# A GNN and mixture-of-experts block on one core: another order of work in the entry stage

## The chip, the cores and the metric

One Trainium2 chip, of which the kernel uses one core. TensorE (PE) multiplies matrices and writes PSUM; VectorE (DVE), ScalarE (ACT) and GpSimd (POOL) work elementwise, of which POOL also issues the gathers by index, and SyncE (SP) issues the plain DMAs. Each engine runs its own list of instructions in order and waits on semaphores. The metric is the device time of one execution in microseconds (us), lower is better.

## The reference, cut to what matters

```python
# x: 10000 x 512, src, dst: 2500 edges (dst sorted), W: 512 x 512, 16 routed experts of width 32, 2 shared
def gnn(x, edge_index, W, b):
    row, col = concat([src, arange(n)]), concat([dst, arange(n)])   # edges and self loops
    dis = rsqrt(segment_sum(ones, row))
    norm = dis[row] * dis[col]
    h = x @ W.T + b
    return relu(segment_sum(norm[:, None] * h[row], col))
x = x + gnn(layernorm(x), ...)
x = x + moe_ffn(layernorm(x))        # softmax gate, top 4 of 16 experts, plus the mean of 2 shared experts
```

The kernel sums the edges' normalised rows first (by destination node) and multiplies the sums by W afterwards, so W is needed only once the node tiles start.

## The kernel before, in words

Nodes are dealt as 125 partitions x 80; a tile g is 4 x 125 nodes, and G = 20 tiles make the **main part**, which runs from about 126 us to the end and keeps PE busy. Ahead of it lies the **entry**, on which the change works. It turns 2500 edges into a table of sums in HBM (`edge_sums`), from which each tile then gathers its rows:

- Indices are read and turned; "hot" matrices (a_src, a_dst, b_src, b_dst) say which partition and column a node has. PE turns a_src and a_dst into at_src and at_dst (`turn_at`, L1446), ACT copies them out of PSUM (`turn_evacuate`, L626). `look_degree` (L1469) and `deg_pick` (L992) look up the degree of each source.
- POOL gathers 20 blocks of 125 source rows (`gather_edges`, L493). Blocks go in three **superblocks** s = 0, 1, 2 of 6, 6 and 8 blocks (`SUPER`).
- For each superblock DVE takes the statistics (`edge_stats`, L1000, L1003) and forms `same` (L934): which edges share a destination, from `dst_bc`, all destinations broadcast to 125 partitions. ACT normalises a block (L641; L636 in superblock 0) and takes its high part (L648), DVE the low part (`edge_lo`, L1052; L1047 in superblock 0). PE sums with `same` as weights (`sum_here(s, i)`, L1518): row i needs 2(i + 1) matmuls of 125x512.
- Sums that began in an earlier superblock are gathered back from the table (`gather_prior(s)`, L505) and, in superblocks 1 and 2, added by a matmul with the identity (`sum_prior(s, i)`, L1526). ACT copies the result out of PSUM (`sum_out`, L652); SP writes it to the table in chunks (`write_sums`, L363, `SUM_CHUNKS`).
- `spread_last` (L1481), `edge_newest` (L958, L961) and `prior_pick` (L976 to L983) find the row of the table for each node or edge; `look_prior` (L1495) is the matmul between them.
- W is read by SP once the first six blocks are in; ACT sums its rows (L674), DVE forms `beta` (L1077, L1079), ACT adds it (L680), PE turns W (`turn_w`, L1531), ACT copies it to `wg_n` (L683), later casts `wg_hi` (L695), and DVE takes `wg_lo` (L1131). All this lies between superblocks 0 and 1, but for the last two.
- The edge norms of the self loops (`s_node`, L1124, L1126) come from `b_norm` (L1093) and 20 matmuls (L1562).

Then the first tiles: POOL computes the scale and shift of the layernorm (`ln1`, L529 to L570) and fetches the tile's rows of the table (`fetch`, L555); ACT scales (`scale1`, L709), DVE adds the fetched rows (`add_edges`, L1166), PE turns the result (L1583) and multiplies by W (L1609). DVE does some clearing (memsets) and w1_lo (L1146) just ahead of `add_edges(0)`. The order on every engine is written out by hand.

## Time and profile before

| | us |
|---|---|
| median of 3 runs | 947.95 (947.83 to 948.35) |
| the profiled execution | 948.56 |
| its span, from first to last instruction | 946.8 |
| TensorE busy | 891.8 (94%) |
| start of the first `add_edges` | 126.21 |

Times in the rows below are counted from the start of the span. Engine times are those of one profiled execution. A row's number after "us" is its busy time; "x6" says that six instructions of one kind are merged; a bracket says how long the engine stood idle ahead of it and what ended that.

### The profile page before, as it was taken

Reading aid. Unit: us, or ns where it says so; the run is one execution under the profiler, and the core shown is the slowest. Engines: PE = TensorE matmul, PEld = TensorE weight load, DVE = VectorE, ACT = ScalarE, POOL = GpSimd, SP = SyncE. Lnnn points to the kernel's source line nnn. Section 1 sums busy time; section 2 is a strip of 40 time slices with the busy share of each in tenths; the row PEclk is TensorE's granted clock in tenths of the full one; section 3 lists DMA queues with packets and bytes.
Section 4 is the critical chain, followed back from the end, with each engine's and each line's share of the span. In section 5 each row is a group of like instructions: output and inputs, shape, how many; then the busy total and the mean of one; then the engine's idle time right before and its main releaser. Section 6 shows DMA issues by size and latency. Waiting matters only on the chain.

```text
span 946.8 us, 12488 instructions
## 1 busy us (share of the span) xinstructions
PE 891.8 (94%) x4012; PEld 720.2 (76%) x4012; DVE 759.0 (80%) x1692; ACT 432.4 (46%) x733; POOL 361.8 (38%) x640
## 2 busy tenths in 40 slices
PE   5789568998999999999999999999999999999998
PEld 5567246876888888888888888888888888888876
DVE  8865758769898898988979888898888988877663
ACT  4556425544445444454444544445444454443431
POOL 8775575444242442424324244242442424110000
PEclk9879869999999999999999999999999999999999
DMA  4965440135453352533525345253352533421302
GB/s 125 244 108 153 155 109 7 29 81 137 86 148 108 82 152 68 145 104 85 152 68 149 89 99 151 68 150 89 98 152 66 151 94 92 105 60 58 88 11 77
DMA packets 74652, 99.23 MB, mean 105 GB/s; under 512 B 43831, under 2 KB 43831, under 8 KB 69587
## 3 DMA queue, kind: packets, MB, share of 16 engines
q1 hardware_dynamic: 49051, 89.01, 35.7%
q0 software_dynamic: 25536, 9.42, 5.1%
q8 instruction: 32, 0.52, 0.2%
q14 instruction: 33, 0.27, 0.1%
HBM read 54.80 MB, written 25.60 MB: 85 GB/s over the span
## 4 chain that ended last, share of the span: by engine, by line
PE 85%; DVE 9%; issue 3%; ACT 1%; SPq 1%; POOL 1%; DMA 0%; DVEq 0%; POOLq 0%; ACTq 0%
PE ps L1650 27%; PE ps L1688 22%; PE ps L1609 22%; PE ps L1681 4%; PE ps L1518 3%; PE ps L1707 2%; PE ps L1526 1%; SPq L390 1%; PE ps L1615 1%; PE ps L1696 1%; DVE z_tile L1166 1%; DVE e_stats L1000 1%; DVE blocks L1178 1%; PE ps L1583 1%; PE ps L1562 0%
## 5 line engine op out<-in xcount | busy, mean ns | idle before, releaser
L529 POOL TENSOR_TENSOR sc<-st 125x4 f32<-125x4 f32 x40 | 9.5, 237 | 357.1 <-DVE st L1157 188.3
L1688 PE MATMUL ps<-w_lo,h_hi 128*125 128x512 f32 x320 | 126.3, 395 | 0.0
L1688 PE MATMUL ps<-w_hi,h_hi 128*125 128x512 f32 x320 | 126.0, 394 | 0.0
L1688 PE MATMUL ps<-w_hi,h_lo 128*125 128x512 f32 x320 | 126.0, 394 | 0.0
L1650 PE MATMUL ps<-xT_hi,w_hi 128*128 128x500 f32 x380 | 108.2, 399 | 4.7 <-issue 3.0
L1225 DVE TENSOR_TENSOR x_tile<-ps,x_tile 125x512 f32<-125x512 f32 x80 | 54.3, 681 | 70.8 <-PE ps L1688 69.0
L555 POOL DMA_INDIRECT u_tile<-edge_sums,table_row x76 | 98.6, 1298 | 28.9 <-issue 21.6
L722 ACT ACTIVATE xn_tile<-x_tile,sc 125x512 f32<-125x512 f32 x80 | 58.7, 805 | 102.7 <-POOL sc L582 92.0
L759 ACT ACTIVATE h_hi<-hid 128x500 fp32r<-128x500 f32 x80 | 48.4, 625 | 122.0 <-DVE hid L1230 122.0
L1650 PE MATMUL ps<-xT_hi,w_lo 128*128 128x500 f32 x380 | 103.3, 394 | 0.0
L1650 PE MATMUL ps<-xT_lo,w_hi 128*128 128x500 f32 x380 | 102.1, 390 | 0.0
L1609 PE MATMUL ps<-wg_hi,zT_lo 128*125 128x512 f32 x320 | 98.5, 403 | 0.0
L1609 PE MATMUL ps<-wg_hi,zT_hi 128*125 128x512 f32 x320 | 88.9, 400 | 0.0
L1609 PE MATMUL ps<-wg_lo,zT_hi 128*125 128x512 f32 x320 | 87.5, 395 | 0.0
L1650 PEld LDWEIGHTS ps<-xT_hi,w_hi 128*128 128x128 f32 x380 | 70.8, 191 | 18.6 <-issue 3.4
L1650 PEld LDWEIGHTS ps<-xT_hi,w_lo 128*128 128x128 f32 x380 | 72.6, 191 | 15.5
L1650 PEld LDWEIGHTS ps<-xT_lo,w_hi 128*128 128x128 f32 x380 | 72.2, 190 | 14.9
L755 ACT ACTIVATE hid<-ps,b 128x500 f32<-128x500 f32 x80 | 53.7, 674 | 41.4 <-PE ps L1650 41.3
L1609 PEld LDWEIGHTS ps<-wg_lo,zT_hi 128*125 128x125 f32 x320 | 59.3, 185 | 15.2
L1688 PEld LDWEIGHTS ps<-w_hi,h_lo 128*125 128x125 f32 x320 | 59.3, 185 | 15.0
L1688 PEld LDWEIGHTS ps<-w_lo,h_hi 128*125 128x125 f32 x320 | 59.3, 185 | 14.9
L1609 PEld LDWEIGHTS ps<-wg_hi,zT_hi 128*125 128x125 f32 x320 | 59.5, 187 | 14.6
(242 smaller groups left out, 1810.9 us busy)
## 6 DMA issues: line engine op xcount, KB each, us to landing
xn_tile<-blocks SPq DMA_DIRECT2D x304, 64.0 KB, 2.0
x_tile<-in_x SPq DMA_DIRECT2D x20, 896.0 KB
z_tile<-blocks SPq DMA_DIRECT2D x272, 64.0 KB
out<-x_tile SPq DMA_DIRECT2D x19, 896.0 KB
x_tile<-in_x SPq DMA_DIRECT2D x20, 104.0 KB
edge_sums<-sums_a SPq DMA_DIRECT2D x3, 672.0 KB
out<-x_tile SPq DMA_DIRECT2D x19, 104.0 KB
edge_sums<-sums_b SPq DMA_DIRECT2D x2, 672.0 KB
```

The lines of the kernel that those rows point to most:

```text
L529: tt(t[0:P, 0, :], stats[0:P, :, 1], stats[0:P, :, 4], ALU.add).then_inc(done, 1)
L555: gp.indirect_dma_start(u_rows(g)[0:P, j, :], None, table, bass.IndirectOffsetOnAxis(table_row[0:P, g * J + j:g * J + j + 1], 0), bounds_c ...
L722: sc.activation(xn_tile[0:P, j, :], x_tile[slot][0:P, j, :], ACT.Identity, bias=sc2[0:P, 11, j:j + 1], scale=sc2[0:P, 9, j:j + 1]).then_in ...
L755: sc.activation(hid[:, m, :], ps[:, ffn1_bank(g, m), 0:GN], ACT.Gelu, bias=b1[:, m:m + 1]).then_inc(act_done, 1)
L759: sc.activation(h_hi[:, m, :], hid[:, m, :], ACT.Copy).then_inc(h_hi_ok, 1)
L1225: v.tensor_tensor(x_j, ps[0:P, ffn2_bank(g, j), :], x_j, ALU.add).then_inc(out_ready, 1)
L1518: op = t.matmul(ps[0:P, sum_bank(s, i), :], same[s][0:P, same_cols(s, i2, i)], rhs, start=i2 == 0 and not low, stop=s == 0 and i2 == i and ...
L1609: op = t.matmul(ps[0:P, GNN_BANK[j], :], lhs[:, j, c, 0:P], rhs[:, c, :], start=n == 0, stop=n == 3 * KC - 1)
L1650: op = t.matmul(ps[:, ffn1_bank(g, m), 0:GN], lhs[:, c, m, :], rhs[:, c].rearrange("p j q -> p (j q)"), start=n == 0, stop=n == 3 * KC - 1)
L1681: t.matmul(ps[0:P, ffn2_bank(g, j), :], lhs[:, MC, j * P:(j + 1) * P], rhs[:, MC, :], start=n == 0, stop=False)
L1688: op = t.matmul(ps[0:P, ffn2_bank(g, j), :], lhs[:, m, j * P:(j + 1) * P], rhs[:, m, :], start=False, stop=m == MC - 1 and n == 2)
L1707: t.matmul(ps[:, SPREAD[m % 2], 0:GN], expert_of[:, m, :], h_hi[:, MC, :], start=True, stop=True).then_inc(spread, 1)
```

## The change

Five things are done differently in the entry, and nothing in the main part.

1. SP reads W and its bias first (in place of the broadcast read of the destinations). ACT sums W's rows, adds beta and copies the turned W back into `wn`, all ahead of superblock 0; PE turns W ahead of the first `sum_here`.
2. `dst_bc` is made on PE by 20 matmuls of a column of the identity, broadcast, with the index rows (`spread_dst`), and copied out by ACT (`spread_out`).
3. In superblock 2 the prior sums are no longer added by PE matmuls and copied by ACT: DVE adds PSUM to the gathered rows (`total(i)`).
4. Superblock 1 takes its root on ACT (`root(1)`), as superblock 0 does, and no longer on POOL. PE's matmuls for the self loops (b_norm) and the gate move from ahead of superblock 2's sums to behind them. POOL splits `ln1(0)` around `fetch(0)` and does `ln1(1)` behind `fetch(1)`. DVE's order behind superblock 2 is new.
5. The table is written in chunks of 3, 2, 1 / 2, 2, 2 / 3, 3, 2 blocks in place of 3, 3 / 3, 3 / 4, 3, 1, and the first-layer expert weights are read half before and half after superblock 1's write.


```diff
-        SUM_CHUNKS = (((0, 3), (3, 6)), ((0, 3), (3, 6)), ((0, 4), (4, 7), (7, 8)))
+        SUM_CHUNKS = (((0, 3), (3, 5), (5, 6)), ((0, 2), (2, 4), (4, 6)), ((0, 3), (3, 6), (6, 8)))
-        W_BANK = [0, 1, 2, 3]
+        DEG_COL, S_COL, GATE_COL, S_BANK, GATE_BANK = 128, 0, 0, 1, 2
+        W_BANK = [0, 1, 0, 1]
+        BC_BANK = [0, 1, 0, 1, 5]
...
-            sp.dma_start(dst_bc[0:P, :], dst.rearrange("(a e) -> a e", a=1).to_broadcast((P, NE))).then_inc(bc_in, 16)
+            sp.dma_start(wn[:, :, :], gnn_w.rearrange("(c p) i -> p c i", p=128)).then_inc(wn_in, 16)
+            sp.dma_start(gb[:, :], gnn_b.rearrange("(c p) -> p c", p=128), allow_slow_non_contiguous=True).then_inc(wn_in, 16)
+            sp.dma_start(gate_n[:, :], gate_w).then_inc(w_in, 16)
-            for b in range(SUPER[0][1]):
-                sp.wait_ge(xe_in[b], 16)
-            sp.dma_start(wn[:, :, :], gnn_w.rearrange("(c p) i -> p c i", p=128)).then_inc(w_in, 16)
...
-                    sp.wait_ge(sum_ready, start + b_end)
+                    if s < NS - 1:
+                        sp.wait_ge(sum_ready, start + b_end)
+                    else:
+                        sp.wait_ge(total_ready, b_end)
...
-                for c in range(KC):
-                    load_w1(c)
+                load_w1(0)
+                load_w1(1)
                 write_sums(1)
+                load_w1(2)
+                load_w1(3)
```

ACT, up to superblock 1, with its new functions (the last hunk stands behind superblock 2):

```diff
+            def spread_out(n):
+                act.wait_ge(bc_turned, n + 1)
+                sc.activation(dst_bc[0:P, n * GN:(n + 1) * GN], ps[0:P, BC_BANK[n], 0:GN], ACT.Copy).then_inc(bc_ready, 1)
+
+            def w_sums(c):
+                act.wait_ge(wn_in, 32)
+                sc.activation(wn[:, c, :], wn[:, c, :], ACT.Copy, accum_out=w_sum[:, c:c + 1]).then_inc(wsum_ready, 1)
+            def root(s):
+                act.wait_ge(e_var, 2 * s + 2)
+                sc.activation(e_sc[0:P, 4, slice(*SUPER[s])], e_sc[0:P, 3, slice(*SUPER[s])], ACT.Sqrt).then_inc(e_root, 1)
+
+            for n in range(2):
+                spread_out(n)
             for n in range(5):
                 turn_evacuate(n, AT_BANK[n])
+            w_sums(0)
+            w_sums(1)
             act.wait_ge(hot_ready, 3)
             sc.activation(a_dst[0:P, :, :], a_dst16[0:P, :, :], ACT.Copy).then_inc(a_dst_ready, 1)
+            for n in range(2, 5):
+                spread_out(n)
             for n in range(5, 10):
                 turn_evacuate(n, AT_BANK[n])
+            w_sums(2)
+            w_sums(3)
-            act.wait_ge(e_var, 2)
-            sc.activation(e_sc[0:P, 4, 0:6], e_sc[0:P, 3, 0:6], ACT.Sqrt).then_inc(e_root, 1)
-            for b in range(*SUPER[0]):
-                scaled_high(b)
-            for i in range(3):
-                sum_out(0, i)
-            act.wait_ge(w_in, 80)
-            for c in range(KC):
-                op = sc.activation(wn[:, c, :], wn[:, c, :], ACT.Copy, accum_out=w_sum[:, c:c + 1])
-                if c < 3:
-                    sum_out(0, 3 + c)
-            op.then_inc(wsum_ready, 1)
-            act.wait_ge(wsum_ready, 3)
+            act.wait_ge(wsum_ready, KC + 2)
             for c in range(KC):
...
-                sc.activation(wg_n[:, c, :], ps[:, W_BANK[c], :], ACT.Copy).then_inc(w_out, 1)
+                sc.activation(wn[:, :, c * 128:(c + 1) * 128], ps[:, W_BANK[c], :].rearrange("p (o q) -> p o q", q=128),
+                              ACT.Copy).then_inc(w_out, 1)
+            root(0)
+            for b in range(*SUPER[0]):
+                scaled_high(b)
+            for i in range(5):
+                sum_out(0, i)
+            root(1)
+            sum_out(0, 5)
...
-                sc.activation(wg_hi[:, c, :], wg_n[:, c, :], ACT.Copy).then_inc(w_hi, 1)
-            for i in range(8):
-                sum_out(2, i)
```

DVE, in three places, and its new function `total`:

```diff
+            dve.wait_ge(wsum_ready, KC)
+            v.tensor_tensor(w_sum[:, :], gb[:, :], w_sum[:, :], ALU.subtract).then_inc(wsum_ready, 1)
+            dve.wait_ge(wsum_ready, KC + 1)
+            v.tensor_scalar(beta[:, :], w_sum[:, :], 1.0 / D, None, ALU.mult).then_inc(wsum_ready, 1)
             edge_stats(*SUPER[0])
...
+            deg_pick(1)
             edge_stats(*SUPER[1])
             edge_var(1)
+            edge_inverse(1)
+            deg_pick(2)
+            edge_refine(1)
+            edge_bias(1)
+            deg_pick(3)
             prior_pick(1)
...
+            edge_bias(2)
+            for i in range(2):
+                edge_same_row(2, i)
+                edge_lo(12 + i)
+            prior_pick(2)
+            for i in range(2, 8):
+                edge_same_row(2, i)
+                edge_lo(12 + i)
+            edge_last(2)
+            dve.wait_ge(e_summed, SUPER[1][1])
+            dve.wait_ge(dis_src_ready, 1)
+            v.tensor_tensor(b_norm[0:P], b_dst[0:P], dis_src[0:P, :].unsqueeze(2).to_broadcast((P, NB, T)), ALU.mult).then_inc(b_norm_ready, 1)
+
+            def total(i):
+
+                dve.wait_ge(prior_in[i], 32 if i < SUPER[1][1] - SUPER[1][0] else 16)
+                dve.wait_ge(e_summed, SUPER[2][0] + i + 1)
+                v.tensor_tensor(sums_a[0:P, i, :], ps[0:P, sum_bank(2, i), :], sums_a[0:P, i, :], ALU.add).then_inc(total_ready, 1)
+
+            total(0)
+            dve.wait_ge(x_loaded[0], 32)
+            for j in range(J):
+                v.bn_stats(st1[0:P, j, :], x_tile[0][0:P, j, :]).then_inc(st1_done, 1)
```

PE, with the new function `spread_dst`:

```diff
+            def spread_dst(n):
+
+                if n >= 2:
+                    pe.wait_ge(bc_ready, n - 1)
+                if n == 4:
+                    pe.wait_ge(at_ready, 3)
+                for i in range(4):
+                    op = t.matmul(ps[0:P, BC_BANK[n], i * P:(i + 1) * P], ident[0:NB, 4 * n + i:4 * n + i + 1].to_broadcast((NB, P)),
+                                  idx_rows_f[:, 1, :], start=True, stop=True)
+                op.then_inc(bc_turned, 1)
...
+                if (s, i) == (2, 7):
+                    pe.wait_ge(total_ready, 1)
+                else:
+                    after(pe, sum_ready, sums_before(s, i))
...
+            pe.wait_ge(w_biased, KC)
+            pe.wait_ge(at_ready, 10)
+            for c in range(KC):
+                turn_w(c)
```

ScalarE first, from its first copies out of PSUM to superblock 0; a_dst, at_src and at_dst are the matrices named above, e_sc the scalars of the layernorm. Before:

```order
L626 ACTIVATE at_src<-ps 125x500 [waits at_turned] x5
L661 ACTIVATE a_dst<-a_dst 125x2500 [waits hot_ready]
L626 ACTIVATE at_dst<-ps 125x500 [waits at_turned] x5
L665 ACTIVATE dis_root<-inv_deg 125x80 [waits inv_ready]
L667 ACTIVATE e_sc<-e_sc 125x6 [waits e_var]
L636 ACTIVATE e_hi_a<-x_tile,e_sc 125x512 [waits e_scalars] x6
L652 ACTIVATE sums_a<-ps 125x512 [waits e_summed] x3
L674 ACTIVATE wn,w_sum<-wn 128x512 [waits w_in]
```

And now:

```order
L672 ACTIVATE dst_bc<-ps 125x500 [waits bc_turned] x2
L637 ACTIVATE at_src<-ps 125x500 [waits at_turned] x5
L676 ACTIVATE wn,w_sum<-wn 128x512 [waits wn_in] x2
L689 ACTIVATE a_dst<-a_dst 125x2500 [waits hot_ready]
L672 ACTIVATE dst_bc<-ps 125x500 [waits bc_turned] x3
L637 ACTIVATE at_dst<-ps 125x500 [waits at_turned] x5
L676 ACTIVATE wn,w_sum<-wn 128x512 [waits wn_in] x2
L697 ACTIVATE dis_root<-inv_deg 125x80 [waits inv_ready]
L700 ACTIVATE wn<-wn,beta 128x512 [waits wsum_ready]
L700 ACTIVATE wn<-wn,beta 128x512 x3
L703 ACTIVATE wn<-ps 128x4x128 [waits w_turned] x4
L680 ACTIVATE e_sc<-e_sc 125x6 [waits e_var]
```

Two row sums of W now stand ahead of the cast of a_dst and two behind the copies of at_dst, and the four biases and four copies of W stand ahead of the root (L667 before, L680 now) that superblock 0 waits for.

TensorE at the end of the entry, from the prior lookup of superblock 2 (newest, at_dst) on; same_a rows are `sum_here(2, i)`. Before:

```order
L1495 MATMUL ps<-newest,at_dst 125x80 [waits prior_rows,sum_ready,at_ready,newest_ready]
L1562 MATMUL ps<-b_norm,a_dst 125x80 [waits b_norm_ready]
L1566 MATMUL ps<-ident,gate_n 128x16 [waits wsum_ready]
L1518 MATMUL ps<-e_hi_a,same_a 125x512 [waits sum_ready,e_split_lo,same_ready]
L1518 MATMUL ps<-low_rows,same_a 125x512
...
L1481 MATMUL ps<-b_last,a_dst 125x80 [waits last_ready]
L1526 MATMUL ps<-sums_a,ident 125x512 [waits prior_in0]
L1518 MATMUL ps<-e_hi_a,same_a 125x512 [waits sum_ready,e_split_lo,same_ready]
...
L1526 MATMUL ps<-sums_a,ident 125x512 [waits prior_in1]
L1526 MATMUL ps<-sums_a,ident 125x512 [waits prior_in7]
L1583 MATMUL ps<-ident,z_tile 128x125 [waits z_ready,gate_in,w_lo]
```

And now:

```order
L1558 MATMUL ps<-newest,at_dst 125x80 [waits prior_rows,sum_ready,at_ready,newest_ready]
L1584 MATMUL ps<-e_hi_a,same_a 125x512 [waits sum_ready,e_split_lo,same_ready]
L1584 MATMUL ps<-low_rows,same_a 125x512
...
L1584 MATMUL ps<-e_hi_a,same_a 125x512 [waits total_ready,e_split_lo,same_ready]
L1631 MATMUL ps<-ident,gate_n 128x16 [waits total_ready,w_in]
L1544 MATMUL ps<-b_last,a_dst 125x80 [waits last_ready]
L1636 MATMUL ps<-b_norm,a_dst 125x80 [waits b_norm_ready]
L1646 MATMUL ps<-ident,z_tile 128x125 [waits z_ready,gate_in,w_lo]
```

The eight matmuls on sums_a are gone, and the b_norm and gate matmuls (L1562, L1566 before; L1636, L1631 now) stand behind the last sum.

VectorE at the same place, from the last spread of superblock 2 (b_last) to the first `add_edges`. Before:

```order
L948 TENSOR_TENSOR b_last<-b_dst,last_row 125x640 [waits last_spread,last_ready]
L958 SCALAR_TENSOR_TENSOR kept<-ps,newest 125x80 [waits newest_ready,last_spread]
L1104 SCALAR_TENSOR_TENSOR table_row<-newest,no_edge 125x80 [waits rows_ready]
L1109 BN_STATS st<-x_tile 125x6 [waits prior_rows,x_loaded0]
L1126 TENSOR_TENSOR s_node<-kept,dis 125x80 [waits s_ready]
L1131 TENSOR_TENSOR wg_lo<-wg_n,wg_hi 128x512 [waits w_hi] x4
L1136 MEMSET z_tile 32x2048
L1140 BN_STATS st<-x_tile 125x6 [waits ln1_done,x_loaded1]
L1142 MEMSET xn_tile 32x2048
L1146 TENSOR_TENSOR w_lo<-w_n,w_hi 128x2560 [waits w_hi]
L1148 MEMSET h_hi 128x500 [waits table_in]
L1166 SCALAR_TENSOR_TENSOR z_tile<-u_tile,dis,z_tile 125x512 [waits z_scaled,u_in,cleared]
```

And now:

```order
L979 TENSOR_TENSOR b_last<-b_dst,last_row 125x640 [waits last_spread,last_ready]
L1149 TENSOR_TENSOR b_norm<-b_dst,dis_src 125x1600 [waits dis_src_ready,e_summed]
L1155 TENSOR_TENSOR sums_a<-ps,sums_a 125x512 [waits e_summed,prior_in0]
L1160 BN_STATS st<-x_tile 125x6 [waits x_loaded0]
L1155 TENSOR_TENSOR sums_a<-ps,sums_a 125x512 [waits e_summed,prior_in1]
L1155 TENSOR_TENSOR sums_a<-ps,sums_a 125x512 [waits e_summed,prior_in7]
L989 SCALAR_TENSOR_TENSOR kept<-ps,newest 125x80 [waits newest_ready,last_spread]
L1171 TENSOR_TENSOR wg_lo<-wn,wg_hi 128x512 [waits w_hi] x4
L1179 MEMSET z_tile 32x2048 [waits w_lo]
L1184 BN_STATS st<-x_tile 125x6 x3
L1196 TENSOR_TENSOR w_lo<-w_n,w_hi 128x2560 [waits w_hi]
L1214 SCALAR_TENSOR_TENSOR z_tile<-u_tile,dis,z_tile 125x512 [waits z_scaled,u_in,cleared]
```

Eight additions on sums_a stand in the way of the table's rows, and b_norm has moved down here from ahead of superblock 2; everything from wg_lo to w1_lo (w_lo) stands behind them.

## Rows read from the trace of the kernel before

**Rows 1.** The page: TensorE's granted clock in 40 slices, and VectorE's costliest group.
```profile
PEclk9879869999999999999999999999999999999999
...
L1225 DVE TENSOR_TENSOR x_tile<-ps,x_tile 125x512 f32<-125x512 f32 x80 | 54.3, 681 | 70.8 <-PE ps L1688 69.0
```

**Rows 2.** The chain of waits around the first `add_edges`: start, us, what.
```profile
116.79 9.42 issue
126.21 2.74 DVE z_tile L1166 x4
```

**Rows 3.** ScalarE's timeline in the entry: start, us, line, operation, idle.
```profile
13.56 2.29 ACT L661 ACTIVATE a_dst<-a_dst 125x2500 f32<-125x2500 bf16 x1 [1.18 <-DVE a_dst L905]
18.73 2.50 ACT L626 ACTIVATE at_dst<-ps 125x500 f32<-125x500 f32 x5 [2.88 <-PE ps L1446]
...
26.21 0.21 ACT L667 ACTIVATE e_sc<-e_sc 125x6 f32<-125x6 f32 x1 [4.82 <-DVE e_sc L1016]
...
35.22 0.62 ACT L674 ACTIVATE wn<-wn 128x512 f32<-128x512 f32 x1
...
44.05 2.56 ACT L680 ACTIVATE wn<-wn,beta 128x512 f32<-128x512 f32 x4 [0.88 <-DVE beta L1079]
...
72.58 0.60 ACT L652 ACTIVATE sums_b<-ps 125x512 f32<-125x512 f32 x1 [0.26 <-PE ps L1526]
```

**Rows 4.** TensorE's timeline in the entry.
```profile
15.47 2.81 PE L1469 MATMUL ps<-deg,at_src 125*125 125x80 f32 x12 [1.83 <-DVE deg L917]
...
46.66 3.68 PE L1531 MATMUL ps<-ident,wn 128*128 128x128 f32 x16 [4.73 <-ACT wn L680]
53.16 0.76 PE L1518 MATMUL ps<-e_hi_b,same_b 125*125 125x512 f32 x1 [2.82 <-DVE low_rows L1052]
...
67.19 5.35 PE L1526 MATMUL ps<-sums_b,ident 125*125 125x512 f32 x12
...
75.10 4.53 PE L1562 MATMUL ps<-b_norm,a_dst 125*125 125x80 f32 x40
...
79.91 0.49 PE L1518 MATMUL ps<-e_hi_a,same_a 125*125 125x512 f32 x1
...
94.22 1.87 PE L1481 MATMUL ps<-b_last,a_dst 125*125 125x80 f32 x16
```

**Rows 5.** VectorE's timeline in the entry.
```profile
21.69 3.65 DVE L1000 BATCH_NORM_STATS2 e_stats<-x_tile 125x6 f32<-125x512 f32 x6
...
33.13 1.28 DVE L1047 TENSOR_TENSOR low_rows<-sums_a,e_hi_a 125x512 fp32r<-125x512 f32 x2
...
67.82 1.81 DVE L1093 TENSOR_TENSOR b_norm<-b_dst,dis_src 125x1600 f32<-125x1600 f32 x1
...
75.30 0.89 DVE L976 TENSOR_TENSOR looked<-ps,b_dst 125x480 f32<-125x480 f32 x2 [5.59 <-PE ps L1495]
...
77.36 1.26 DVE L934 SCALAR_TENSOR_TENSOR same_a<-dst_bc,node_f,not_before 125x1000 fp32r<-125x1000 int32 x1
...
88.17 0.83 DVE L948 TENSOR_TENSOR b_last<-b_dst,last_row 125x640 f32<-125x640 f32 x1
...
101.28 2.49 DVE L1131 TENSOR_TENSOR wg_lo<-wg_n,wg_hi 128x512 fp32r<-128x512 f32 x4
...
113.43 2.83 DVE L1146 TENSOR_TENSOR w_lo<-w_n,w_hi 128x2560 fp32r<-128x2560 f32 x1 [0.77 <-ACT w_hi L770]
```

**Rows 6.** GpSimd's timeline: a gather that waited for the table, an operation beside DVE.
```profile
78.68 1.75 POOL L505 DMA_INDIRECT sums_a<-edge_sums,prior_row  x1 [9.47 <-DMA edge_sums<-sums_b]
...
114.13 2.18 POOL L566 TENSOR_TENSOR sc<-sc,dis2x 125x4 f32<-125x4 f32 x1
```

**Rows 7.** Stretches: length, busy time (and count) of each engine, granted clock, DMA.
```profile
31.00:35.00 4.00, 4.00 (x12) 2.96 (x12) 3.98 (x8) 1.95 (x4) 3.39 (x3) 0.59 0.94 167
...
46.00:59.00 13.00, 9.32 (x29) 7.26 (x30) 6.11 (x17) 10.84 (x17) 7.17 (x5) 0.50 1.01 193
```

**Rows 8.** The read of the GNN bias (gb, issued at 2.93): us to landing.
```profile
DMA to landing us min/median/max: 11.0/11.0/11.0
```

More of the change, by code:

```diff
@@ L517, in _ @@
                 gather_edges(b)
-            edge_rstd(1)
             gather_prior(1)
@@ new lines, in total @@
+            def total(i):
[6 more added lines that the diff above has]
+                v.bn_stats(st1[0:P, j, :], x_tile[0][0:P, j, :]).then_inc(st1_done, 1)
+            for i in range(1, 8):
+                total(i)
```

191 lines of the change are left out of this document (90 added, 101 removed).

## The prediction

> **What bounds the kernel now.** I read the page first. TensorE runs at 94% of the span and its granted clock reads 9 tenths or more in all slices but four, and these lie in the first six [rows 1]. So the main part is TensorE's and is left as it is; whatever the change is worth must show as an earlier start of the main part. The chain of waits says when that is: the first addition of fetched rows to z_tile starts at 126.21 us, after 9.42 us of waiting that began behind GpSimd's layernorm [rows 2]. My sum follows the start of this instruction, call it S, and takes the rest of the chain behind it as it stands.
>
> Then the timelines of the entry. Three stretches stand out. Between the sums of superblock 0 and 1, TensorE waits 4.73 us for the bias on W, turns W in 3.68 us, and waits 2.82 us for the first low part, which is held up by ScalarE's copies of W [rows 4]. Ahead of superblock 2 it does the self-loop matmuls from 75.10, and the first sum comes at 79.91 [rows 4]. At the end, the seven sums are done by 94.22 [rows 4], but prior sums by matmul and copies by ScalarE, the write, two layernorms and a fetch still take 32 us to S.
>
> **Step 1: the start, a loss.** ScalarE is free for W at 12.4 (the cast of a_dst starts at 13.56 after 1.18 idle) [rows 3]. The bias gb landed at 13.9 before (11.0 us from issue at 2.93) [rows 8], behind the broadcast read of 1.2 MB; it now stands behind W's 1.0 MB and is issued earlier. I take 13.0, and 10 to 18 as ends. Two row sums at 0.62 plus a short read-out, 0.7 each [rows 3], end at 14.4, the cast (2.29) at 16.7, the third copy of dst_bc (0.6, as a copy of 512 columns takes) at 17.3 [rows 3]. Only then may TensorE make the fifth part of dst_bc. No row shows this matmul; the nearest is the f32 one of 80 columns, 40 records in 4.53 us or 0.23 us per matmul [rows 4], so 0.9 for four; the bound below is nothing, above it is twice that. The degree matmuls then start at 18.2 and no longer at 15.47 [rows 4]: +2.7. The first two parts cost nothing: ScalarE is idle until 9.9 (12.4 less 2.5 for five copies like those of at_dst), waiting for TensorE, which waits for DVE. If that cover were gone, they would add some 2 us. The copies of at_dst end at 21.2 + 2.7 = 23.9 [rows 3], two more row sums at 25.3, beta on DVE at 25.8, and only behind it DVE begins superblock 0's statistics, which began at 21.69 [rows 5]: +4.1.
>
> The bias on W (2.56 [rows 3]) ends at 28.5. Turning W took 3.68 at half clock [rows 4, 7], and a last copy of 0.60 followed, 4.3; with two banks and TensorE at its upper level I take 3.9 (2.4, the copies alone, to 5). The root of superblock 0 follows at 32.4, before at 26.21 [rows 3]: **+6.2**. The statistics are ready at 25.8 + 4.5 = 30.3 and lie hidden under W.
>
> **Step 2: the gap that W leaves.** Superblock 0's work is the same, 6.2 later. DVE ends its last low part at 34.41 + 6.2 = 40.6 [rows 5]. What it did from there to beta (until 44.05 [rows 3]) took 9.6; beta's two instructions go out, the reciprocal and refinement of root(1) come in, +0.7; then a memset, the first `same` row and the first low part, 1.8. TensorE starts superblock 1 at 52.7 in place of 53.16: of the 11.2 us that lay between the superblocks (from 46.66 less 4.73) 6.7 are gone, because DVE's list is now the bound. Cumulative: **−0.5**. The matmuls then run as before, at half clock until 59 [rows 7], since the idle time ahead of them (4.6 us or so) is like that before W was turned (4.73).
>
> **Step 3: prior sums of superblock 1.** They and ScalarE's copies stay, 67.19 to 73.18 [rows 3, 4], now to 72.7. The rows are gathered in time. The table landed 5.5 us after superblock 1's last copy (73.18 to 78.68 [rows 3, 6]); four gathers took 9.42 from the end of GpSimd's other work to landed data [rows 2], two more add 1.75 each [rows 6]. Even at 8 us for the table, 48.8 + 8 + 12.9 = 69.7, while the last matmul needs its rows at 71.2.
>
> **Step 4: superblock 2.** ScalarE normalises block 12 and takes its high part (1.4), DVE the low part (0.7): the first sum starts at 74.8 instead of 79.91, **−5.1**. Of this 4.6 is the self-loop and gate matmuls, which go behind the sums. DVE now has two rows ahead of prior_pick (75.30 to 77.36, 2.06) [rows 5], so TensorE waits for the third row until 80.1. Sums 3 to 8 are 66 matmuls at 0.235 us at the upper clock: 95.6. I add 1.5 for the clock: between 31 and 35 it read 0.59 after a stretch of short work with waits [rows 7], which is what 74.8 to 80.1 will be. So the last sum ends at 97.1. DVE's eight rows and b_last took 77.36 to 89.00 [rows 5]; with prior_pick among them they end at 86.7, b_norm (1.81 [rows 5]) at 88.5, so `total(0)` is ready long before `sum_here(2, 7)` asks for it. A `total` is DVE's group of adding PSUM to SBUF, 681 ns [rows 1]: seven of them keep up, and the last ends at 97.8. Eight matmuls (0.9 each by 5.35 for six [rows 4]), one stall of TensorE, and eight copies leave the path. The eight gathers of prior sums start at 78.6, when prior_pick is done (78.68 before [rows 6]), and land by 78.6 + 9.4 + 4 x 1.75 = 95.0: not in the way.
>
> **Step 5: to the first add.** TensorE does the gate (0.4) and the spread (1.87 [rows 4]), 99.3; DVE finds the table's rows in four small instructions, 100.3. Its list from wg_lo to w1_lo took 101.28 to 116.26 [rows 5], 15.0, of which 0.77 is a wait in the last row; another wait for GpSimd goes, the self-loop scale and the memset of h_hi come in. I take 14.4, and S at **114.7**. The table lands 5.5 us after its last block, 103.3, and the fetch has landed 9.4 later, 112.7: hidden by 2.0 us. SP now issues this last write ahead of the read of tile 2 and of the second-layer weights, which go out at about 110, when main_free comes; they are wanted only behind the first tile's product, so I cost their delay at nothing, and at its own length if that cover is short. If that slack were gone, each microsecond of a later table would be one of S.
>
> **Sum.** +6.2 − 6.7 (gap) − 4.6 (self loops and gate) and −6.4 behind superblock 2 give S = 114.7, 11.5 earlier than 126.21. The profiled execution took 948.56: 937.1. It stood 0.6 above the median of the runs, so **936.5** against 947.95.
>
> **Rivals.** *The clock stays up* (0.10). If it dips neither in superblock 0, where the low level lay in 31 to 35 [rows 7], nor in 2, and comes back early in superblock 1, 3 to 4 us more go: 933. For it: TensorE has W and dst_bc to work on early. Against: the waits on low parts are as they were.
>
> *GpSimd is blocked* (0.08). A layernorm operation of four columns, mostly 0.2 us, took 2.18 and ended at 116.31, with DVE's w1_lo (113.43 to 116.26) [rows 5, 6]. DVE's w1_lo now lies beside fetch(1), and ln1(1) beside `add_edges(0)`. One or two such blocks make ln1(1) late for the second tile, by 1 to 3 us: 938.5. The Trainium skill, page "SBUF — State Buffer", section "Who interferes with whom", says that a DVE operation with two SBUF inputs and a GpSimd operation that reads SBUF exclude each other for a whole instruction; by that rule this rival is the case wherever the two meet, and the trace agrees at 114.13.
>
> *The start costs more* (0.14). W or gb at 18 costs 5 us, slow matmuls of dst_bc 1, a longer turn 1, a third clock dip 2: 939 to 943.
>
> *Slower* (0.03). ScalarE's list waits for W, and everything of superblock 0 stands behind it. Each us of W past 13.0 is one lost; from 24.5 on the gain is gone, and at 27 it is 950.5. Against: 1.2 MB and gb landed by 13.9.
>
> **Chances.** Forecast (934 to 938.5) 0.63, the rivals above 0.35, no change 0.02. This kernel's measurement can tell about 0.2% (1.9 us) from no change: faster 0.95, same 0.02, slower 0.03. Range of 8 in 10: 932.5 to 940.5.
>
> **What would show it.** The root on e_sc at 32.4; first sum of superblock 1 at 52.7, of superblock 2 at 74.8, a wait of some 2.5 us for the third; last `total` at 97.8; the first fetch near 103; DVE without a wait ahead of `add_edges` at 114.7. I am wrong if ScalarE idles ahead of W's first sum, if the fetch lands after DVE is ready, or if the main part's own length changes.

## The result and the profile after

The changed kernel takes **941.31 us** (median of 5, 940.5 to 943.19) beside 948.35 for the kernel before on the same chip: ratio 0.9925, 95% interval 0.9911 to 0.994, so faster by 7.0 us (0.75%). The forecast was 936.5, 11.5 less than before; 941.31 lies just above the range. The profiled execution took 940.62 us, its span is 938.9.

The page first: busy time and count of TensorE, and the granted clock in 40 slices.

```profile
PE 892.8 (95%) x4036; PEld 724.2 (77%) x4036; DVE 764.1 (81%) x1704; ACT 430.5 (46%) x731; POOL 364.1 (39%) x639
PEclk8978788999999999999999999999999999999999
```

Six slices now read below 9 tenths, all within the first seven (up to 164 us); before it was four, all within the first six [rows 1]. Next the chain of waits between the end of superblock 2's sums and the second tile (start us, us, what):

```profile
97.39 1.92 PE ps L1544 x16
...
110.67 1.27 POOL blocks L556
...
112.25 1.28 POOL blocks L556
113.53 5.10 issue
118.62 1.27 POOL blocks L556
...
124.98 0.21 POOL sc L577
...
125.28 2.47 DVE st L1205 x4
...
128.99 0.75 DVE z_tile L1214
...
129.78 1.09 PE ps L1646 x4
```

S, the start of the first `add_edges`, is not on this chain: it comes at 114.43, below. The chain goes through GpSimd's second fetch, which has a hole of 5.10 us, and the layernorm behind it. The timelines of POOL and DVE (start, busy, engine, line, operation, and in brackets the idle time before it) show what lies there:

```profile
110.67 1.27 POOL L556 DMA_INDIRECT blocks<-edge_sums,table_row  x1 [0.18 <-issue]
112.25 6.07 POOL L556 DMA_INDIRECT blocks<-edge_sums,table_row  x1 [0.30 <-issue]
118.62 1.27 POOL L556 DMA_INDIRECT blocks<-edge_sums,table_row  x1 [0.30 <-issue]
```

```profile
111.76 2.75 DVE L1196 TENSOR_TENSOR w_lo<-w_n,w_hi 128x2560 fp32r<-128x2560 f32 x1
114.43 2.72 DVE L1214 SCALAR_TENSOR_TENSOR z_tile<-u_tile,dis,z_tile 125x512 f32<-125x512 f32 x4
125.28 2.47 DVE L1205 BATCH_NORM_STATS2 st<-x_tile 125x6 f32<-125x512 f32 x4 [4.14 <-POOL sc L577]
128.99 2.72 DVE L1214 SCALAR_TENSOR_TENSOR z_tile<-blocks,dis,z_tile 125x512 f32<-125x512 f32 x4
```

One gather takes 6.07 us where its neighbours take 1.27. It starts during w1_lo, and ends 1.17 us after the last of the four `add_edges(0)`. GpSimd's ln1(1) is late by that, DVE waits 4.14 us for it, and `add_edges(1)` starts 14.56 us after `add_edges(0)`; it was 10.73 before (136.94 less 126.21). So 11.78 us were gained up to S and 3.83 lost behind it: 7.95, and the spans differ by 946.8 − 938.9 = 7.9. From `add_edges(1)` to the end both kernels take 809.9 us.

The rows that answer to steps 1 to 4 [rows 3, 4], ACT and then PE:

```profile
12.39 0.66 ACT L676 ACTIVATE wn<-wn 128x512 f32<-128x512 f32 x1
31.55 0.20 ACT L680 ACTIVATE e_sc<-e_sc 125x6 f32<-125x6 f32 x1
```

```profile
50.81 0.76 PE L1584 MATMUL ps<-e_hi_b,same_b 125*125 125x512 f32 x1 [5.75 <-DVE same_b L965]
73.43 0.47 PE L1584 MATMUL ps<-e_hi_a,same_a 125*125 125x512 f32 x1
78.66 0.76 PE L1584 MATMUL ps<-e_hi_a,same_a 125*125 125x512 f32 x1 [2.42 <-DVE same_a L965]
```

And the last `total`, on VectorE:

```profile
97.16 0.69 DVE L1155 TENSOR_TENSOR sums_a<-ps,sums_a 125x512 f32<-125x512 f32 x1 [3.03 <-DMA sums_a<-edge_sums,prior_row]
```

### The profile page after: what moved, and what is told of

Read it like the earlier page. It is cut to its first block, busy times and chain, and to the rows that moved or that the text cites. A ratio compares the mean times of both kernels' runs of the same rounds, so it can differ in the third digit from the quotient of the medians.

```text
span 938.9 us, 12575 instructions
## 1 busy us (share of the span) xinstructions
PE 892.8 (95%) x4036; PEld 724.2 (77%) x4036; DVE 764.1 (81%) x1704; ACT 430.5 (46%) x731; POOL 364.1 (39%) x639
## 4 chain that ended last, share of the span: by engine, by line
PE 84%; DVE 9%; issue 2%; ACT 2%; POOL 1%; SPq 1%; DMA 0%; DVEq 0%; POOLq 0%
PE ps L1713 27%; PE ps L1751 23%; PE ps L1672 21%; PE ps L1744 4%; PE ps L1584 3%; PE ps L1770 2%; SPq L390 1%; PE ps L1678 1%; PE ps L1759 1%; DVE blocks L1226 1%; DVE z_tile L1214 1%; PE ps L1592 1%; POOL blocks L556 1%; DVE st L1205 1%; DVE x_tile L1262 1%
## 5 line engine op out<-in xcount | busy, mean ns | idle before, releaser
L556 POOL DMA_INDIRECT u_tile<-edge_sums,table_row x76 | 101.1, 1330 | 31.1 <-issue 23.7
```

The lines of the kernel that those rows point to most:

```text
L556: gp.indirect_dma_start(u_rows(g)[0:P, j, :], None, table, bass.IndirectOffsetOnAxis(table_row[0:P, g * J + j:g * J + j + 1], 0), bounds_c ...
```

## The experiments

Edits are to the changed kernel unless one is named. "S" is the start of `add_edges(0)`, "S to 2" the time from it to `add_edges(1)`, "gather" the longest of fetch(1), all in us and from the profiled execution; the time is a median, and the ratio is to the kernel before on the same chip.

| run | us | ratio (95%) | S | S to 2 | gather |
|---|---|---|---|---|---|
| before | 948.35 | | 126.21 | 10.73 | 1.70 |
| changed | 941.31 | 0.9925 (0.9911 to 0.994) | 114.43 | 14.56 | 6.07 |
| e1_w2_late | 942.20 | 0.9929 (0.9916 to 0.9942) | 117.63 | 14.57 | 6.07 |
| e2_w1lo_late | 934.34 | 0.9851 (0.9825 to 0.9876) | 111.23 | 12.99 | 1.68 |
| e3_both_late | 935.28 | 0.9849 (0.983 to 0.9868) | 111.47 | 12.98 | 1.67 |
| e4_row_ahead | 941.54 | 0.9902 (0.9874 to 0.9929) | 117.80 | 14.54 | 7.48 |
| e5_w1lo_split | 944.07 | 0.9954 (0.9939 to 0.9969) | 115.25 | 14.57 | 6.27 |
| e6_s_first | 934.77 | 0.9862 (0.9848 to 0.9877) | 110.92 | 12.08 | 1.67 |
| e7_fill_sums | 934.84 | 0.9861 (0.9844 to 0.9878) | 111.40 | 12.09 | 1.30 |
| e8_fill_both | 935.34 | 0.9863 (0.9849 to 0.9878) | 110.30 | 12.35 | 1.77 |
| e9_memsets_between | 938.02 | 0.9900 (0.9881 to 0.9918) | 116.98 | 12.98 | 1.76 |
| e10_prior_by_pe | 949.62 | 1.0017 (1.0006 to 1.0027) | 125.61 | 11.17 | 1.28 |
| e11_w_between | 943.05 | 0.9951 (0.9938 to 0.9963) | 113.08 | 14.58 | 6.07 |
| e12_dst_by_dma | 951.70 | 1.0040 (1.0028 to 1.0052) | 122.25 | 14.54 | 6.06 |
| e13_w1lo_on_gather | 934.74 | one run | 113.07 | 10.61 | 2.92 |
| e14_one_operand | 937.23 | one run | 114.49 | 11.39 | 2.88 |
| e15_stats_late | 934.88 | 0.9868 (0.9846 to 0.989) | 110.27 | 10.31 | 1.38 |
| e16_w1lo_again | 933.89 | 0.9854 (0.9831 to 0.9877) | 110.63 | 12.97 | 1.80 |

In the profiled executions of e1, e4, e9 and e12 TensorE kept its lower pace longer at the start, told in the last section. In e1, e4 and e9 the root of superblock 0 comes at 36.4 to 36.6 for that, and S 2.5 to 3.4 us later; in e12 the root waits for W in any case. "S to 2" and the gathers are not touched by it.

**What holds the gather: the weights' read, or VectorE?** e1, the read of w2 behind the second fetch:

```diff
                 sp.wait_ge(main_free, 1)
+                sp.wait_ge(u_aside_in, 16 * J)
                 sp.dma_start(w2_n[:, 0:MC, :], re_w2...
```

> The changed kernel with one edit: SP issues the reads of w2 and b2 (1.3 MB, DMA engines 100% busy from 112 to 116 in the trace after) only when all four gathers of fetch(1) have landed. In the changed kernel the second gather of fetch(1) takes 6.07 us (112.25 to 118.32) where its neighbours take 1.27. Theory A (VectorE's operations on two SBUF operands, w1_lo from 111.76 and add_edges(0) to 117.15, keep GpSimd from writing descriptors): the gather stays at 5 to 6 us and add_edges(1) at 129.0; 941 us or up to 2 us more, since w2 now lands later. Theory B (the gather waits for DMA engines or a queue that the w2 read fills): the gather takes 1.3 to 1.8 us, ln1(1) starts about 4.5 us earlier, add_edges(1) begins at 124.5 to 125.5, and the time is 937 to 938.

e2, w1_lo moved out of the way (e3 has both edits):

```diff
-            dve.wait_ge(w_hi, KC + 1)
-            v.tensor_tensor(w1_lo[...], w1_n[...], f32(w1_hi[...]), ALU.subtract).then_inc(w_lo, 1)
...
                 z_low(1, 2)
+                dve.wait_ge(w_hi, KC + 1)
+                v.tensor_tensor(w1_lo[...], w1_n[...], f32(w1_hi[...]), ALU.subtract).then_inc(w_lo, 1)
                 z_low(1, 3)
```

> The changed kernel with one edit: w1_lo (one VectorE subtraction of 2.75 us) runs ahead of the last z_low of group 1, at about 139, and no longer at 111.76 beside fetch(1). Theory A (VectorE blocks GpSimd): the second gather of fetch(1) falls from 6.07 us to 1.3 to 2.5 us (add_edges(0) still overlaps fetch(1)), add_edges(0) starts at 112.7 to 113.5, which is when fetch(0) and the scaling by ACT are over, and add_edges(1) at 123.5 to 125: 936 to 938 us. Theory B (the w2 read fills the DMA engines): the gather still takes 5 to 6 us, add_edges(1) stays within 1 us of 129, and the time is 940 to 941.5.

> Both edits of the two runs ahead together. If only one of the two is the cause, this equals that one's run within 1 us (a late w2 read may cost up to 2 us more). If each alone gives nothing or half and both give 4 us or more, the two causes act together: GpSimd is blocked first by w1_lo and then by the DMA engines. Expected by theory A 936 to 939, by theory B 936 to 939 too; what tells is the difference to the two single edits.

The timeline of POOL, of e1 and then of e2:

```profile
115.44 6.07 POOL L557 DMA_INDIRECT blocks<-edge_sums,table_row  x1 [0.30 <-issue]
```

```profile
111.62 1.52 POOL L556 DMA_INDIRECT blocks<-edge_sums,table_row  x1 [0.30 <-issue]
113.44 1.68 POOL L556 DMA_INDIRECT blocks<-edge_sums,table_row  x1 [0.31 <-issue]
```

Without w2's transfer the gather still takes 6.07; with it and without w1_lo it takes 1.52, and the kernel 934.34 us, 7 us less than the changed one: DVE starts `add_edges(0)` 3.20 us earlier and `add_edges(1)` 4.77. Theory B is out. e3 equals e2 within its interval: the late read costs and brings nothing that these runs can tell.

Only 4.8 of the 7 us show at `add_edges(1)`. The rest lies behind it and goes with TensorE's clock. PE from 140 to 160 (us, busy, granted clock, DMA share, GB/s), in the changed kernel, e3, e2 and e16:

```profile
140.00:160.00 20.00, 16.52 (x71) 0.83 0.00 1
140.00:160.00 20.00, 16.18 (x76) 0.91 0.00 1
140.00:160.00 20.00, 16.12 (x89) 1.00 0.03 7
140.00:160.00 20.00, 16.10 (x88) 1.00 0.04 7
```

The part behind `add_edges(1)` takes 809.9 us in the changed kernel and in e3, and 806.4 and 806.6 in the profiled executions of e2 and e16 (the same edit), where the clock stays at its upper level. The ten times of e2 and e16 fall into two groups, five of 930.4 to 932.4 and five of 935.8 to 937.1; the changed kernel's five are all 940.5 or more. Against the upper group the move is worth about 5 us, as the 4.77 of the profile has it. Why the clock stays up in half of the executions was not tried.

**Is it the place or the length?** e4 issues one gather of fetch(1) ahead of `ln1_shift(0)`; e5 does w1_lo in four.

```diff
                 fetch(0)
+                fetch(1, 0, 1)
                 ln1_shift(0)
-                fetch(1)
+                fetch(1, 1, J)
```

> The changed kernel with one edit: the first gather of fetch(1) is issued ahead of ln1_shift(0), in the 2.06 us in which GpSimd waits for s_node (108.23 to 110.30). Both theories: the gathers of fetch(1) move 1.57 us earlier, so that the one that collides is the second or third. Theory A: w1_lo starts as before at 111.76, two gathers instead of one are done by then, the third takes 5 to 6 us, ln1(1) starts 1.6 us earlier, and the time falls by 1 to 1.6 us to 939.7 to 940.3. Theory B: the same, since w2's transfer begins at 112 as well. If ln1_shift(0) is late behind the gather (more than 0.1 us), add_edges(0) is late by as much.

```diff
-            v.tensor_tensor(w1_lo[:, :, :, :], w1_n[:, :, :, :], f32(w1_hi[:, :, :, :]), ALU.subtract)...
+            for c in range(KC):
+                op = v.tensor_tensor(w1_lo[:, c, :, :], w1_n[:, c, :, :], f32(w1_hi[:, c, :, :]), ALU.subtract)
```

> The changed kernel with w1_lo at its old place (111.76, beside fetch(1)) but in four subtractions of 128 x 640 in place of one of 128 x 2560, about 0.7 us each, 2.9 us together. The run with w1_lo moved away showed that w1_lo is what holds the gather (1.52 us in place of 6.07), while the four add_edges operations of 0.68 us beside it add only 0.25 to 0.41 us to a gather. Theory long (one operation of 2.75 us holds GpSimd off, short ones let it in between): the gather beside w1_lo takes 1.5 to 2.5 us and the time falls by 4 to 5 us, to 936 to 937.5. Theory any (every such operation in a row without a gap holds it off): the gather still takes 5 to 6.5 us and the time stays at 941 to 942.

POOL and DVE of e4, then of e5:

```profile
114.20 7.48 POOL L556 DMA_INDIRECT blocks<-edge_sums,table_row  x1 [0.18 <-issue]
117.80 2.72 DVE L1215 SCALAR_TENSOR_TENSOR z_tile<-u_tile,dis,z_tile 125x512 f32<-125x512 f32 x4
```

```profile
112.86 6.27 POOL L556 DMA_INDIRECT blocks<-edge_sums,table_row  x1 [0.30 <-issue]
112.37 2.95 DVE L1197 TENSOR_TENSOR w_lo<-w_n,w_hi 128x640 fp32r<-128x640 f32 x4
115.25 2.73 DVE L1216 SCALAR_TENSOR_TENSOR z_tile<-u_tile,dis,z_tile 125x512 f32<-125x512 f32 x4
```

In e4 the gather starts 1.41 us earlier against DVE's list and takes 1.41 us longer: nothing gained. It ends at 121.68, 1.16 after the last `add_edges(0)` (120.52). In e5 four short operations hold it as one long one did, until 1.15 after 117.98, and the time is no better (944.07). So theory "long" fell: a row of such operations, one right behind the other, holds the gather too.

**Which property, and until when?** e9 puts four memsets between w1_lo and `add_edges(0)`; e13 does so too and puts s_node first, so that w1_lo lies on a gather; e14 gives w1_lo a second operand in PSUM (one column, read again and again; what it writes is then not the low part of w1, so that this run is for its times alone).

```diff
# e9
+            v.tensor_tensor(w1_lo[...], w1_n[...], f32(w1_hi[...]), ALU.subtract)
             v.memset(lg[...]); v.memset(comb[...]); v.memset(b2_n[...]); v.memset(f32(h_hi[...]))
-            v.tensor_tensor(w1_lo[...], w1_n[...], f32(w1_hi[...]), ALU.subtract)
```

> The changed kernel with w1_lo moved ahead of four memsets (lg, comb, b_n, h_hi, 1.5 us together): VectorE has the same work up to add_edges(0), but w1_lo (2.75 us, from about 110.2) is followed by the memsets and no longer at once by add_edges(0). In four runs the held gather ended 3.81 us after w1_lo's end, and also 1.17 us after the end of add_edges(0); the two can't be told apart there. Theory one (the hold lasts only as long as w1_lo, and the gather then needs some 3.8 us): the held gather ends at 116.8, fetch(1) at 121.5 with one more gather to go, no gain. Theory two (operations on two SBUF operands right behind each other prolong it; memsets let GpSimd in): the first gather of fetch(1) ends 1.2 to 1.5 us after w1_lo, at 114.2 to 114.5, the others take 1.3 to 1.7, fetch(1) ends at 119 to 119.5 in place of 121.5: 939 to 939.5 us.

```diff
# e13
+            (kept, s_node)
             for j in range(J):
                 v.bn_stats(st1[0:P, j, :], x_tile[1][0:P, j, :])...
-            (kept, s_node)
+            v.tensor_tensor(w1_lo...)
             (memsets of lg, comb, b2_n, h_hi)
-            v.tensor_tensor(w1_lo...)
```

> The changed kernel with s_node ahead of the statistics of group 1, then w1_lo, then the four memsets (1.5 us), then add_edges(0): w1_lo now runs beside the second gather of fetch(1) and is followed by memsets, not by add_edges(0). Theory one (a held gather ends 3.8 us after w1_lo's end, whatever follows): the held gather ends 3.8 us after w1_lo. Theory two (it is let in at the first instruction that doesn't read two SBUF operands): it ends 1.2 to 1.5 us after w1_lo, 3.5 to 4.2 us in all, and fetch(1) ends some 2.3 us earlier than in the changed kernel, measured from the first gather of fetch(0).

```diff
# e14
-            v.tensor_tensor(w1_lo[...], w1_n[...], f32(w1_hi[...]), ALU.subtract)
+            v.tensor_tensor(w1_lo[...], w1_n[...], ps[:, GATE_BANK, 0:1].to_broadcast((128, KC * (MC + 1) * 128)), ALU.subtract)
```

> The changed kernel, but w1_lo subtracts one column of a PSUM bank from w1_n and no longer w1_hi from w1_n, so that its second operand lies in PSUM and only one in SBUF (the low part of w1 is then another number; the work, 128 x 2560 elements, and its place are the same). Theory two operands (what holds GpSimd is the second read of SBUF): the gather beside w1_lo takes 1.3 to 1.8 us in place of 6.07 and add_edges(1) starts at 124.5 to 126. Rival (any long operation of VectorE on SBUF, or its 2560 columns of output): it stays at 5 to 6 us.

```profile
109.64 2.92 POOL L556 DMA_INDIRECT blocks<-edge_sums,table_row  x1 [0.30 <-issue]
108.60 2.80 DVE L1190 TENSOR_TENSOR w_lo<-w_n,w_hi 128x2560 fp32r<-128x2560 f32 x1
111.36 0.07 DVE L1191 MEMSET lg<- 125x16 f32 x1
```

```profile
112.30 1.28 POOL L556 DMA_INDIRECT blocks<-edge_sums,table_row  x1 [0.30 <-issue]
...
115.47 2.88 POOL L556 DMA_INDIRECT blocks<-edge_sums,table_row  x1 [0.30 <-issue]
111.81 2.75 DVE L1196 TENSOR_TENSOR w_lo<-w_n,ps 128x2560 fp32r<-128x2560 f32 x1
```

In e13 the gather is let in as w1_lo ends (111.40) and the memsets begin: it ends at 112.56, 1.16 later, as by theory two. In e14, of the same length and place, the two gathers beside w1_lo take 1.28 each: the second operand in SBUF is what holds GpSimd (one run). The last gather there, begun inside `add_edges(0)` (both operands in SBUF too), takes 2.88 and ends 1.14 after it. In e9 w1_lo met not a gather but `ln1_shift(0)`, four columns wide, which took 2.70 us. That did not set S, since VectorE there went through its list to `add_edges(0)` without a wait. That the fetch then took 1.27 to 1.76 per gather agrees with both theories there.

**What the parts of the change were worth.** e10 takes the prior sums of superblock 2 back to TensorE and ScalarE, e11 turns W between superblocks 0 and 1 again, e12 reads the destinations by a broadcast DMA again, ahead of W.

```diff
# e10
-            total(0) ... total(7)                       (DVE)
+            for i in range(7): sum_here(2, i)           (PE)
+            spread_last(2); sum_prior(2, 0); sum_here(2, 7)
+            for i in range(1, 8): sum_prior(2, i)
+            for i in range(8): sum_out(2, i)            (ACT)
# e11, PE (ACT's bias and copies likewise)
-            for c in range(KC): turn_w(c)               (ahead of superblock 0)
             for i in range(6): sum_here(0, i)
+            for c in range(KC): turn_w(c)
# e12, SP (spread_dst and spread_out are gone)
+            sp.dma_start(dst_bc[0:P, :], dst.rearrange("(a e) -> a e", a=1).to_broadcast((P, NE)))...
             sp.dma_start(wn[:, :, :], ...
```

> The changed kernel with the prior sums of superblock 2 added by matmuls of TensorE and the sums copied by ScalarE, as before the change. The prediction priced this part at 6.4 us behind superblock 2 (eight matmuls of 0.9, one stall, copies). Theory sum: add_edges(0) starts 6 to 7 us later than 114.4. But VectorE, free of the totals, does w1_lo while it waits, ahead of fetch(1), so that the gather of 6.07 us is not there and the 3.9 us lost behind add_edges(0) come back: 941.3 + 6.4 - 3.9 = 943.8 us (942.5 to 945). Rival (the held gather has another cause): 947 to 948.

> The changed kernel with W's bias, turning and copies back between superblocks 0 and 1, while its read, row sums and beta stay early. Theory sum of the prediction (W ahead of superblock 0 moves its root by what W takes, about 5 us, and is repaid since VectorE's list, not W, then sets the start of superblock 1 at 50.8): here the root comes at 27.5 to 28, VectorE's list is 4 to 5 us earlier too, and W now costs its 4.3 us between the superblocks beside that list, so the first sum of superblock 1 comes at 48 to 51: between 3 us faster and the same, 938 to 941.5. Rival (ScalarE's bias and copies of W stand ahead of superblock 1's high parts and delay them as before, when the gap was 11.2 us): first sum at 52 to 53, 943 to 944.

> The changed kernel with dst_bc read by a broadcast DMA of 1.2 MB again, ahead of W on SP's queue, and without the 20 matmuls and five copies that replaced it. Theory: the matmuls of dst_bc cost what the degree matmuls come later, 2.7 us predicted; without them they start at 15.5. But W and gb land behind 1.2 MB more, at 17 to 20 in place of before 12.4, and ScalarE's list waits for them at its first row sum: the root of superblock 0 comes 3 to 6 us later than 31.6, and the time is 943 to 946. Rival (W is wanted late enough that the DMA order doesn't matter): 938.5 to 940.

The chain of e10 and SP's queue of e10:

```profile
116.69 8.83 DMA u_tile<-edge_sums,table_row
```

```profile
116.24 0.39 SPq L413 DMA_DIRECT2D w_n<-in_L_ffn_re_w  x1
```

VectorE of e10 up to S:

```profile
117.74 2.75 DVE L1192 TENSOR_TENSOR w_lo<-w_n,w_hi 128x2560 fp32r<-128x2560 f32 x1
125.61 2.74 DVE L1210 SCALAR_TENSOR_TENSOR z_tile<-u_tile,dis,z_tile 125x512 f32<-125x512 f32 x4 [5.12 <-DMA u_tile<-edge_sums,table_row]
```

ScalarE of e12:

```profile
24.16 0.63 ACT L677 ACTIVATE wn<-wn 128x512 f32<-128x512 f32 x1 [11.79 <-DMA gb<-in_L_gnn_b]
```

e10 loses all: 949.62 where 943.8 was expected, and S is 11.2 us later. VectorE's own list is 6.0 us later (w1_lo at 117.74, 111.76 in the changed kernel), close to the 6.4 of the prediction; then it waits 5.12 us for `fetch(0)`, and this was missed. `fetch(0)` starts at 111.89, 9.9 later than in the changed kernel, and its last gather lands 8.83 us after its start. The read of w2 (issued at 116.24) now lies beside it, where the changed kernel issues that read at 110.26, when the gathers of fetch(0) have been issued. That this read is what delays the landing fits the times; no run moved it. The 3.4 us behind S came back as expected ("S to 2" 11.17). e11 is 1.7 us slower than the changed kernel by the medians (the intervals just touch), with S even 1.35 earlier in the profile: turning W ahead of superblock 0 bought 0 to 2 us. With W turned between the superblocks again, superblock 1's first sum still comes at 50.47 (50.81 in the changed kernel, 53.16 before); so the early read, row sums and beta, together with the root on ScalarE and VectorE's order, had closed the gap that step 2 speaks of; which of them did most was not separated. In e12 gb lands at 24.16 instead of before 12.39, ScalarE stands for 11.79 us, and the kernel is 0.4% slower than before (943 to 946 was expected): with the broadcast ahead of W, part 1 does not pay. A broadcast behind W was not tried.

**Can more be had?** e6 is e2 with s_node first and the memsets behind z_low(0); e7 is e6 with 20 transposes of the identity ahead of the third row of superblock 2; e8 is e7 with 56 more ahead of `turn_z(0, 0)`; e15 is e6 with `stats1(2)` behind `add_edges(1)`; e16 is e2 again.

```diff
# e6, DVE (and w1_lo late, as in e2)
+            (kept, s_node)
             for j in range(J): v.bn_stats(st1[0:P, j, :], x_tile[1][0:P, j, :])
-            (kept, s_node)
-            (memsets of lg, comb, b2_n, h_hi)
             add_edges(0)
             for j in range(J): z_low(0, j)
+            (memsets of lg, comb, b2_n, h_hi)
# e7, PE
             for i in range(8):
+                if i == 2:
+                    for n in range(20): t.transpose(ps[:, 2, 0:128], ident[:, :], ident[:, :])
                 sum_here(2, i)
# e8, PE
+            for n in range(56): t.transpose(ps[:, 4, 0:128], ident[:, :], ident[:, :])
             for j in range(J): turn_z(0, j)
# e15, DVE
-            stats1(2)
             residual1(0, 0)
             add_edges(1)
+            stats1(2)
```

> The kernel with w1_lo late, and VectorE's order ahead of add_edges(0) changed: kept and s_node ahead of the statistics of group 1 (2.47 us), and the four memsets (lg, comb, b_n, h_hi, together 1.5 us) behind z_low(0). In the run with w1_lo late alone, s_node ended at 109.7 and add_edges(0) started at 111.2. Theory path (VectorE's own queue sets the start of add_edges(0)): s_node at 107.0, ln1_shift(0) at 108.3 right behind fetch(0), add_edges(0) at 109.8 to 110.3 when fetch(0) has landed, fetch(1) and all behind it 1.3 us earlier: 932.5 to 933.5 where the run with w1_lo late had 934.3. Rival: the memsets now delay stats1(2) by 1.5 us behind a late ln1(1), or w2 lands late (its read starts some 9 us later): no gain, 934 to 936.

> The kernel of the run before this one, and on TensorE 20 transposes of the identity into a free bank ahead of the third row of superblock 2's sums, 2.4 us, where it waits 2.42 us for same_a at full clock and then runs 14 matmuls at the lower clock (0.43 us apart in place of 0.235: 14 x 0.195 = 2.7 us). Theory clock: the sums of superblock 2 run at 0.235 from the third row on, end 2.5 to 2.7 us earlier if nothing else is late; but the last total then waits for the last gather of prior sums, which is over by 92.8 and lands by 95: a gain of 1.5 to 2.5 us. Rival: VectorE, which makes same_a and the low parts, sets the rows anyway, or the transposes end late: within 0.5 us of the run before.

> The kernel of the run before this one, and 56 transposes of the identity (6.7 us at full clock) between the last sum of s and turn_z(0,0), where TensorE stands idle for some 7 to 9 us and then works at the lower clock for 8 us (16 transposes and 16 matmuls at half rate). Theory clock: turn_z(0) and the first matmuls of group 0 run at full rate; if TensorE set the time there, 3 us less. Rival: until ln1(1) is done and group 1's rows are scaled (about 122) TensorE has to wait anyway: it waits longer ahead of turn_z(1,0), with 0 to 1 us gained.

> The kernel of the run with s_node first and w1_lo late, with the statistics of group 2 (2.47 us on VectorE) behind add_edges(1) and no longer ahead of residual1(0,0). There TensorE waited 1.35 us for add_edges(1) at 123.8, 3.17 for xn_tile at 143.3 and 1.82 at 151.7. Theory queue (VectorE's own order makes the first of these waits): add_edges(1) starts 2 us earlier and the wait of 1.35 us is gone: 933 to 934, where that run had 934.8. Rival (TensorE's later waits for the second layernorm take it up): the waits at 143 and 152 grow by as much, no gain.

> The kernel with only w1_lo late, a second time, beside the run above on the same chip, to tell the two versions apart: it had 934.3 us (930.4 to 937.1). Expected 933.5 to 935.5; it is the better of the two only if the one above is over 934.5.

PE of e8, where the third row comes without the low clock (78.66 was followed by rows 0.43 apart), and the waits of e8 behind it:

```profile
78.66 0.46 PE L1584 MATMUL ps<-e_hi_a,same_a 125*125 125x512 f32 x1 [0.22 <-issue]
101.29 6.33 PE L1780 MATMUL ps<-ident 128*128 128x128 f32 x56 [0.42 <-DVE wg_lo L1171]
111.11 1.93 PE L1649 MATMUL ps<-ident,z_tile 125*128 125x125 f32 x8 [3.49 <-DVE z_tile L1205]
```

The chain of e8 ahead of the last `total`:

```profile
91.50 5.55 DMA sums_a<-edge_sums,prior_row
97.07 0.70 DVE sums_a L1155
```

None of them beats e2 by its median. In e7 and e8 superblock 2's matmuls stay at 0.235 apart, but the last `total` comes at 97.07 in e8 as in the changed kernel (97.16): the last gather of prior rows, issued at 91.50, lands 5.55 us later, beside the write of the first chunk of this superblock (from 91.09 on). In e8 `turn_z(0)` still starts at half pace, 3.49 us after the transposes, so these bought nothing. e6 and e15 bring `add_edges(1)` to 123.00 and 120.58 (e2: 124.22), and TensorE's wait for xn_tile grows from 2.03 us in e2 to 3.17 in both: the rival's case. Behind the wait the clock is low again (0.91 and 0.83 from 140 to 160, 1.00 in e2), which fits the rest of what they lose behind `add_edges(1)`. The best version stays **e2, 934.34 and 933.89 us**, ratio 0.985, 14 us less than before and 7 less than the changed kernel, though e6, e7 and e15 lie within 1 us of it and between its two groups.

## Why the prediction was wrong, point by point

- *Step 1, the root of superblock 0 at 32.4*: 31.55. W and gb were there at 12.39 (13.0 was assumed). Right, and 0.85 us earlier.
- *Step 2, first sum of superblock 1 at 52.7*: 50.81, with half pace behind it as said. It is 1.9 us earlier than the sum has it: 0.85 from step 1, the rest from DVE's list, whose last low part of superblock 0 ended at 39.07 (40.6). The cause, DVE's list as the bound, is borne out by `same_b` as the releaser of the 5.75 us wait.
- *Step 4*: first sum of superblock 2 at 73.43 (74.8), third row at 78.66 (80.1). The low clock cost 14 matmuls x 0.195 = 2.7 us instead of 1.5, and the last sum ended at 97.04 (97.1): two small errors that cancel. "Land by 95.0: not in the way" was wrong: the last `total` waited for its gather (3.03 us, above), and in e8, whose gathers are issued at the same times, the last lands at 97.05. Sums and gathers end together, and making the sums alone faster gave nothing (e7, e8).
- *Step 5, S at 114.7*: 114.43, without a wait ahead of it. The sum of the four parts was right to 0.3 us. The 6.4 for the prior sums is near the 6.0 by which e10 delays VectorE's list, but taking them back moves S by 11.2, because the fetch then lands 5.12 us behind that list: the price of a part taken back alone is another than its term in the sum.
- **The step that failed** is the first one: "takes the rest of the chain behind it as it stands". Behind S 3.83 us were lost, on one gather held from 112.25 to 118.32. That is the whole miss of the profiled execution: 937.1 forecast, less 0.27 for S, plus 3.83 gives 940.7, and it took 940.62. The rest of the distance from 936.5 to the median of 941.31 is that this execution lies 0.7 below its median, while the one before lay 0.6 above the median used. The mechanism was named as a rival, *GpSimd is blocked*, with "ln1(1) late by 1 to 3 us" and a chance of 0.08. It was mis-sized: the held gather made ln1(1) 4.8 us late, because the hold reached through `add_edges(0)` too (in e13, where memsets follow w1_lo, the gather takes 2.92 us and not 6.07). It was also rated too low: a chance of 0.08 was given where each of the meetings it rested on (w1_lo beside fetch(1)) followed from the forecast's own times: w1_lo last in DVE's list at S − 2.7, and fetch(1) from about 110 on (103.3 and four gathers). In the kernel before w1_lo met only one layernorm operation, since DVE then waited 9.4 us for the fetch [rows 2].
- The rule cited there of the Trainium skill, page "SBUF — State Buffer", section "Who interferes with whom" (a DVE operation with two SBUF inputs and a GpSimd operation that reads SBUF exclude each other for a whole instruction), is borne out by e14 (1.28 with the operand in PSUM) and e13. Its "whole instruction" is too short for back-to-back ones: seven boundaries between eight operations in e5 did not let the gather in (6.27 us). But `add_edges` alone made a gather 1.6 us longer in e14 and only 0.25 and 0.41 in e2, where the first of the two ended (113.14) before `add_edges(0)` did (113.97): when the gap between two operations is enough stays open.
- *Rivals*: the clock stayed up only in superblock 0 (1.00 from 34.3 to 45.1, where before it read 0.59 from 31 to 35): its sums took 10.7 us in place of 12.6, and TensorE then waited that much longer for DVE's list. It was 0.50 in superblock 1, and low for 14 matmuls in superblock 2. The start did not cost more. *Slower, W late*: not the case here, but e12 shows the price: W 11.8 us later, 10.4 us more.
